# A gated cross-attention and feed-forward block: 2,048 tokens cut into 256, three times 512, and 256

## The diff under test

The units are now 256 tokens, three times 512, and 256, so that a unit of 512 takes the second half of one chunk and the first half of the next. Only the first unit uses direct products. The last unit uses the seven block products with blocks of 128 tokens: each block then fills one PSUM bank with four tiles of 128 columns (before, two groups of two tiles of 256 columns), and is one step for the other engines. S2 is made by VectorE, S1, S3 and S4 by GpSimd at other places; the correction of `out_scale` goes from VectorE to GpSimd; the factor `row_scale` is computed some groups ahead of its use; GpSimd holds back six pieces of W1 until `rstd` of unit 1 is done.

```diff
+UNITS = NC + 1
...
+        def halves_of(c):
+            return [0] if c in (0, UNITS - 1) else both
+
+        def half(c, h):
+            return max(2 * c - 1, 0) + h
...
+        def groups(c):
+            return range(1 if c == UNITS - 1 else Q)
+
+        def width_of(c):
+            return HALF // 2 if c == UNITS - 1 else HALF
+
+        def tiles_in(c, q):
+            return slice(0, KH // 2) if c == UNITS - 1 else slice(2 * q, 2 * q + 2)
...
                 for k in range(KH):
                     if (i, k) in [(0, piece) for piece in ACT_PIECES]:
                         continue
+                    if (i, k) == (1, 2):
+                        pool.wait_ge(rstd_done, 2)
                     nc.gpsimd.tensor_scalar(W1[:, i, k], k1_sb[:, i, k], weight_scale[:, 1:2],
                                             weight_scale[:, 2:3], ALU.mult, ALU.add).then_inc(W1_done, 1)
...
+            correct_out_scale(0)
+            pool.wait_ge(row_scale_done, 2)
+            for k in range(KH // 2):
+                nc.gpsimd.tensor_tensor(S["S1"][:, k], second[:, k], second[:, KH // 2 + k],
+                                        ALU.add).then_inc(S_done["S1"], 1)
...
+                if n is None:
+                    keep_block(r11, "B11", 0)
+                    first_hi(0)
+                    keep_block(r12, "B12", 0)
+                    for name in ("B22", "B21"):
+                        block_hi(name)
+                    difference_hi("T2")
+                    keep_first_product(0)
...
+                    if n == 10:
+                        value_scale(1)
+                    if n == 12:
+                        residual(1)
+                    if n == 13:
+                        normalise(1, both)
+                dve.wait_ge(S_done["S1"], KH // 2)
+                V.tensor_tensor(S["S2"][:], S["S1"][:], W1[:, 0, 0:KH // 2],
+                                ALU.subtract).then_inc(S_done["S2"], KH // 2)
+                split_lo(1)
+                finish_rows(0)
...
+                def block_product(name, weights, features):
+
+                    for u in groups(c):
+                        pe.wait_ge(bank_free[name], pair_count(c, u))
+                        for m, tile in enumerate(range(KH // 2)[tiles_in(c, u)]):
+                            for i, ready in enumerate((operand_hi, operand_lo)):
+                                for k in range(KH // 2):
+                                    if m == 0 and k % 2 == 0:
+                                        pe.wait_ge(ready[features], pair_count(c, k // 2 if n is not None else 0))
+                                    last = nc.tensor.matmul(product_ps(c, name, u)[:, m],
+                                                            weights[:, k, tile * P:(tile + 1) * P],
+                                                            operand[features][i][:, k, 0:width_of(c)],
+                                                            start=(k == 0 and i == 0),
+                                                            stop=(k == KH // 2 - 1 and i == 1))
+                        last.then_inc(product_mm, step_of(c))
...
-            mlp(0, 0, 0, [1])
-            mlp(0, 1, 1, both)
-            for c in range(1, NC):
-                transformed_chunk(c, c + 1 if c + 1 < NC else None)
+            first_unit()
+            for c in range(1, UNITS):
+                transformed_unit(c, c + 1 if c + 1 < UNITS else None)
```

More of the change, by code:

```diff
@@ L26 @@
 Q = KH // 4
-UNIT = 2 * HALF
 N_SCALE = 2.0 ** 6
@@ new lines, in out_tiles, with in_groups, block_ps, product_ps @@
+        def out_tiles(c, name, u):
+            first = half_of(name).start
+            return slice(first + tiles_in(c, u).start, first + tiles_in(c, u).stop)
+        def in_groups(c, names, name, q):
+            return names.index(name) * len(groups(c)) + q
+        def block_ps(c, name, q):
+            return hid[in_groups(c, order, name, q) % NF][:, :].rearrange("p (m n) -> p m n", n=width_of(c))
+        def product_ps(c, name, u):
+            return hid[in_groups(c, products, name, u) % NF][:, :].rearrange("p (m n) -> p m n", n=width_of(c))
@@ L304, in _ @@
                 sp.dma_start(xT_sb[:, c], xT[:, c]).then_inc(xT_in[c], 16)
[L306 to L310, removed]
+            for c in range(UNITS - 1):
+                sp.wait_ge(rows_done, T * c + TB)
+                for h in halves_of(c):
+                    g = half(c, h)
+                    sp.dma_start(out_rows[:, g // HALVES, span([g % HALVES])],
+                                 x_sb[:, g // HALVES, span([g % HALVES])]).then_inc(stored, 16)
+            for t in tiles_of(1):
+                sp.wait_ge(rows_done, T * NC - TB + t - TB + 1)
                 sp.dma_start(out_rows[:, NC - 1, t], x_sb[:, NC - 1, t]).then_inc(stored, 16)
-            sp.wait_ge(stored, 16 * (NC - 1 + T))
+            sp.wait_ge(stored, 16 * (NC * HALVES - 1 + TB))
         @block.gpsimd
@@ L384, in _ @@
             first, second = W1[:, 0], W1[:, 1]
[L385 to L390, removed]
@@ L415, in _ @@
+                if c == 1:
+                    for k in range(KH // 2):
+                        nc.gpsimd.tensor_tensor(S["S4"][:, k], first[:, KH // 2 + k], S["S2"][:, k],
+                                                ALU.subtract).then_inc(S_done["S4"], 1)
+                for name in ("C11", "C21", "C22", "C12") if c + 1 < UNITS else ("C11", "C21", "C22"):
+                    for u in groups(c):
+                        at = slice(None), out_tiles(c, name, u), tokens_of(c, name)
                         pool.wait_ge(total_relu[name], pair_count(c, u))
-                        nc.gpsimd.tensor_tensor(h2[1][at], total[name][:, pair(u)], h2[0][at],
-                                                ALU.subtract).then_inc(out_lo[name], 1)
+                        nc.gpsimd.tensor_tensor(h2[1][at], total[name][group(c, u)], h2[0][at],
+                                                ALU.subtract).then_inc(out_lo[name], step_of(c))
+                    if name == "C11" and c + 1 < UNITS:
+                        correct_out_scale(c + 1)
@@ L419, in _, with root @@
         @block.scalar
         def _(act):
[L421 to L429, removed]
+            def root(r, c):
+                s = span(halves_of(c))
+                act.wait_ge(r.aggregated, c + 1)
+                nc.scalar.activation(r.log[:, s], r.mean_var[:, s, 1], ACT.Ln, bias=eps[:]).then_inc(r.log_done, 1)
+                act.wait_ge(r.log_done, c + 1)
+                nc.scalar.activation(r.guess[:, s], r.log[:, s], ACT.Exp, scale=-0.5).then_inc(r.guess_done, 1)
@@ L449, in split_hi, with first_unit @@
                                          scale=weight_scale[:, 0:1]).then_inc(nT_hi_done[h], 1)
-            def mlp(c, part, next_c, halves):
-                tokens = columns(part)
-                width = tokens.stop - tokens.start
+            def first_unit():
                 for n in range(HB):
                     hi = (h1, h2)[n // KH][0]
[L457 to L460, removed]
+                    act.wait_ge(hidden_mm, n + 1)
+                    nc.scalar.activation(hi[:, n % KH, 0:HALF], bank(n)[:, 0:HALF], ACT.Relu).then_inc(hi_done, 1)
+                    if n == 3:
@@ L481, in difference_hi @@
                 def difference_hi(name):
-                    for q in range(Q):
+                    for q in groups(c):
                         act.wait_ge(diff_done[name], pair_count(c, q))
-                        nc.scalar.activation(operand[name][0][:, pair(q)], diff[name][:, pair(q)],
-                                             ACT.Copy).then_inc(operand_hi[name], 1)
+                        nc.scalar.activation(operand[name][0][group(c, q)], diff[name][group(c, q)],
+                                             ACT.Copy).then_inc(operand_hi[name], step_of(c))
@@ L488, in keep_first_product @@
                 def keep_first_product(u):
                     act.wait_ge(product_mm, product_count(c, "P1", u))
-                    nc.scalar.activation(p1[:, pair(u)], product_ps("P1", u), ACT.Copy).then_inc(p1_done, 1)
+                    nc.scalar.activation(p1[group(c, u)], product_ps(c, "P1", u),
+                                         ACT.Copy).then_inc(p1_done, step_of(c))
                 def split_total(name):
-                    for u in range(Q):
+                    for u in groups(c):
+                        kept = total[name][group(c, u)]
@@ L603, in then, with row_stats, aggregate @@
                 return next(step)
-            def variance(r, c, halves):
-                tiles = range(T)[span(halves)]
-                for t in tiles:
-                    n = then(V.bn_stats(r.stats[:, t], x_sb[:, c, t]))
+            def row_stats(r, c, h):
+                for i, t in enumerate(tiles_of(h)):
+                    n = then(V.bn_stats(r.stats[:, t], x_tile(c, h, i)))
+                return n
+            def aggregate(r, c, n):
```

(198 more changed lines are left out.)

524 lines of the change are left out of this document (221 added, 303 removed).

## What the kernel has to compute

```python
x = x + tanh(g_xattn[0]) * xattn(layernorm(x), ctx, mask, Wq, bq, Wk, bk, Wfc, bfc)
x = x + tanh(g_ffn[0]) * ffn(layernorm(x), k0, k1, k2, s0, s1, s2)

def ffn(x, k0, k1, k2, s0, s1, s2):
    w = lambda k: where(k, 1.0, -1.0)
    h = relu(s0 * concat([x, -x]) @ w(k0)) * 2
    h = relu(s1 * h @ w(k1)) * 2
    return s2 * h @ w(k2)
```

## The kernel as it stood

| what | value |
|---|---|
| time, median of 3 runs | 196.12 us (196.03 to 196.58) |
| profiled execution, its own time | 196.1 us |
| its span | 194.3 us |
| TensorE matmul busy | 188.9 us (97%) |
| VectorE busy | 132.7 us (68%) |
| GpSimd busy | 100.8 us (52%) |
| ScalarE busy | 97.9 us (50%) |
| granted TensorE clock | 1.00 |

### Profiler output for the unedited kernel

One profiled execution on the slowest core, in us unless ns is written; L12 is line 12 of the kernel. 1 busy time (PEld: TensorE's weight loads), 2 busy tenths in 40 slices (PEclk: granted clock), 3 DMA queues, 4 the chain that ended last, 5 costly groups with the idle time before them and its releaser, 6 DMA issues.

```text
span 194.3 us, 4152 instructions
## 1 busy us (share of the span) xinstructions
PE 188.9 (97%) x1629; PEld 165.6 (85%) x1629; DVE 132.7 (68%) x328; ACT 97.9 (50%) x224; POOL 100.8 (52%) x113
## 2 busy tenths in 40 slices
PE   7999999999998999999999999999999999999994
PEld 3978888988986888998899889998898888888883
DVE  1677998768587679946985479937895177443531
ACT  4564641443605288750565289750646379604620
POOL 3577992366653447960264047950355048942640
PEclk9999999999999999999999999999999999999999
DMA  6999400000000020000000110000000110000002
GB/s 191 331 414 409 183 2 3 0 0 5 0 0 3 19 89 5 0 0 3 0 0 3 45 63 3 0 5 2 0 3 0 68 43 0 0 3 0 3 29 79
DMA packets 3907, 9.75 MB, mean 50 GB/s; under 512 B 432, under 2 KB 1328, under 8 KB 3888
## 3 DMA queue, kind: packets, MB, share of 16 engines
q1 hardware_dynamic: 3312, 8.44, 11.4%
q10 hardware_dynamic: 576, 1.05, 1.6%
HBM read 7.39 MB, written 2.10 MB: 49 GB/s over the span
## 4 chain that ended last, share of the span: by engine, by line
PE 93%; DVE 3%; ACT 1%; issue 1%; DVEq 0%
PE hid L1047 38%; PE hid L969 12%; PE aux L1100 11%; PE hid L1035 11%; PE aux L1014 4%; PE aux L892 3%; PE hid L934 3%; PE aux L915 3%; PE aux L1138 2%; PE aux L927 2%; PE hid L1108 1%; DVE x_sb L673 1%; PE aux L1108 1%; DVE xn L686 1%; PE aux L907 1%
## 5 line engine op out<-in xcount | busy, mean ns | idle before, releaser
L416 POOL TENSOR_TENSOR h_lo<-diff_T,h_hi 128x512 f16<-128x512 f32 x18 | 20.9, 1172 | 32.9 <-ACT diff_T L499 32.9
L410 POOL TENSOR_TENSOR T_lo<-diff_T,T_hi 128x512 f16<-128x512 f32 x24 | 27.0, 1158 | 9.6 <-ACT T_hi L485 9.6
L1047 PE MATMUL hid<-T_lo,S 128*128 128x256 f16 x144 | 21.6, 273 | 0.0
L1047 PE MATMUL hid<-T_hi,S 128*128 128x256 f16 x144 | 21.6, 273 | 0.0
L497 ACT ACTIVATE h_hi<-diff_T 128x512 f16<-128x512 f32 x18 | 11.3, 627 | 16.2 <-DVE diff_T L780 16.1
L1035 PE MATMUL hid<-nT_hi,W 128*128 128x256 f16 x96 | 18.3, 273 | 0.0
L1035 PE MATMUL hid<-nT_lo,W 128*128 128x256 f16 x96 | 18.3, 273 | 0.0
L969 PE MATMUL hid<-h_hi,W 128*128 128x256 f16 x128 | 16.6, 273 | 0.0
L969 PE MATMUL hid<-h_lo,W 128*128 128x256 f16 x128 | 16.6, 273 | 0.0
L404 POOL TENSOR_TENSOR h_lo<-r,h_hi 128x512 f16<-128x512 f32 x6 | 6.9, 1157 | 17.3 <-ACT h_hi L505 17.3
L1047 PEld LDWEIGHTS hid<-T_lo,S 128*128 128x128 f16 x144 | 14.1, 98 | 1.6
(11 more groups left out here) (169 smaller groups left out, 451.6 us busy)
## 6 DMA issues: line engine op xcount, KB each, us to landing
k_sb<-k SPq DMA_DIRECT2D x3, 512.0 KB, 9.0
xT_sb<-xT SPq DMA_DIRECT2D x3, 512.0 KB, 13.0
x_sb<-x SPq DMA_DIRECT2D x3, 512.0 KB, 12.2
out<-x_sb SPq DMA_DIRECT2D x3, 512.0 KB, 2.6
xT_sb<-xT SPq DMA_DIRECT2D x2, 256.0 KB, 7.6
out<-x_sb SPq DMA_DIRECT2D x4, 128.0 KB, 1.9
wfc_bfc_sb<-wfc_bfc ACTq DMA_DIRECT2D x1, 384.0 KB, 7.3
wkT_sb<-wkT ACTq DMA_DIRECT2D x1, 256.0 KB, 3.6
```

The costliest lines, as they stand in the source:

```text
L410: nc.gpsimd.tensor_tensor(lo[:, pair(q)], diff[name][:, pair(q)], hi[:, pair(q)], ALU.subtract).then_inc(operand_lo[name], 1)
L416: nc.gpsimd.tensor_tensor(h2[1][at], total[name][:, pair(u)], h2[0][at], ALU.subtract).then_inc(out_lo[name], 1)
L1047: last = nc.tensor.matmul(product_ps(name, u)[:, m], weights[:, k, column:column + P], operand[features][i][:, k], start=(k == 0 and i == ...
```

## Forecast, written ahead of the run

TensorE, busy 97% of the span, was taken to bound the kernel; -1.8 (arithmetic), +0.7 (spacing), +1.5 (last-unit stall) and about 0 (front) gave +0.4 us: 196.5 us, range 194.8 to 200.5.

## Timing with the edit

About level: a run takes 0.25% less time than it did.

The change makes the kernel faster by a quarter of a per cent: 195.79 us (median of 20 runs) against 196.24 us, a ratio of 0.9975 with a 95% interval of 0.9965 to 0.9985. The profiled execution has a span of 193.9 us where it had 194.3 us, at the same granted clock of 1.00.

What follows compares the result with a forecast made beforehand.

Steps and rivals of the forecast that it cites:

- the front: Chain through the normalisation, to hide behind the first 256 tokens: earlier row_scale -0.6 us, held-back weight pieces +0.5 us, about 0.
- holding back six weight pieces: At the front, GpSimd's delayed W1 pieces: may cost 0.5 us.
- The -0.6: At the front, taking row_scale out of the chain through the normalisation: saves about 0.6 us.
- The spacing of the short matmuls: 128-column block-product matmuls in the last unit: 55 to 60 ns each, 0 to 1.4 us above the ideal.
- The wait in the last unit: Second product needs the last block's low half; VectorE done at 7.0 us, TensorE wants it at 5.5: about 1.5 us stall.
- The two together: Last unit: matmul saving -1.8 us, spacing above the ideal +0.7 us, and stall +1.5 us.
- The way to the other side: Last unit: loads fit wholly at 55 ns and blocks arrive in time, so the saving stands: 194.6 us; no separate chance given.
- its own -1.8 us: Last 256 tokens: 288 short matmuls at about 55 ns, 15.8 us, replace 160 long ones, 17.6 us.
- the stated range: Whole kernel's time: 194.8 to 200.5 us around the predicted 196.5 us.

## Afterwards

### Why the prediction was wrong

The forecast was +0.4 us, 196.5 us, slower the likeliest; the kernel became 0.45 us faster (ratio 0.9975, 0.9965 to 0.9985), so the direction was wrong.

**The main cause.** The gain comes from the seam between the direct products and the first unit of 512, and not from the arithmetic, which saves 1.35 us and gives 1.19 us back in a new wait. Before, the second direct unit took 25.38 us for 24.03 us of TensorE's work: TensorE stood ahead of the transposes until VectorE had written the normalised tokens. After, the single direct unit takes 24.46 us, of which 0.23 us are lost at that seam, so 1.12 us are won. The kernel before with nothing but `row_scale` computed two groups earlier and ScalarE's logarithm and exponential put behind its part of group 13 (a direct unit has 16 groups of matmuls ahead of its last layer, 0 to 15) took 195.12 us: its unit takes 24.03 us, and it is faster than the whole change. The writes of the normalised tokens begin 15.47 us after the unit's first layer in the kernel before, and 14.34 us after it both in that kernel and in the changed one. The changed kernel with its last 256 tokens by direct products took 195.93 us, the same as the change within its error: the seven products on narrow blocks contribute some 0.1 us.

**The account** of TensorE's time, in us: matmuls of the two wide layers of 256 tokens, 17.47 (160 of 256 columns) to 16.12 (288 of 128 columns), -1.35; the new wait in the last unit, +1.19; the seam, -1.12; eight score instructions that left the start-up and now stand between the units, +0.85. In sum -0.43, against -0.37 between the first unit's start and the last row, and -0.45 of the medians.

**The step that failed: the front.** The prediction put the seam at -0.6 for the earlier `row_scale` and +0.5 for holding back six weight pieces, and entered it in the sum as about 0. It was -1.12 us.
- The -0.6 was right by itself: the kernel before with that move alone took 195.72 us, its unit 0.60 us less. But the prediction stopped there. In the diff ScalarE's logarithm and exponential also move from ahead of group 13 to behind it, so that VectorE does not wait for that group between the statistics and the normalised tokens. In the kernel before with both moves this brings the other 0.75 us: the writes begin 0.54 us earlier still, and the first two take 1.34 us and not 1.57 us.
- The six pieces of W1 that GpSimd holds back cost nothing that the trace shows. They end at 29.6 us, and TensorE goes on without a gap at 29.09 us, with the last of them needed later in that group.
- The prediction did not see GpSimd beside VectorE. In the kernel before the second write of normalised tokens, 128x256, takes 1,245 ns where the others take 405 ns, and GpSimd's piece of S4 runs from 59.75 us for 1.25 us. With only GpSimd's last three pieces later, the kernel before took 195.28 us, its unit 0.82 us less. The change does not take this away: in the changed kernel GpSimd's pieces of S1 run from 32.86 to 37.43 us, one write takes 1,247 ns, and TensorE's transposes, 1.13 us and not 0.90 us, lose the 0.23 us there. With the two moves undone in the changed kernel the writes begin 0.89 us later, but the sums end at 37.32 us, soon after, and the first two writes take 0.93 us; so that cost only 0.23 us of TensorE's time (196.15 us). The changed kernel with S1 elsewhere was not run, so that the last 0.23 us would come back is not shown.

**A term left out.** The scores of tokens 768 to 1,023 were done in the start-up, where TensorE waits anyway. With the new cut they belong to a later unit, and 8 more score instructions stand between the units, 0.85 us. The start-up grew no shorter for it: the first unit starts at 17.98 us instead of 17.95 us. This went against the change and hid most of the first mistake.

**Two terms with the right mechanism.** The spacing of the short matmuls, forecast at 55 to 60 ns from the lengths of the weight loads, is 56.0 ns. The wait in the last unit, forecast at 1.5 us with VectorE done 7.0 us after the unit's start and TensorE asking after 5.5 us, costs 1.19 us: VectorE is done after 6.6 us, TensorE asks after 5.6 us and stands for 1.0 us. Without that wait (the second product reading a block that is long ready) the kernel took 194.50 us. The two together were forecast at +0.4 us and are -0.16 us. They miss by 0.56 us, the seam by 1.1 us, and the term left out took 0.85 us of that back, so that the small size of the total error is partly luck. The way to the other side, with all of the saving and no wait, was put at 194.6 us; its own -1.8 us gives 194.3 us, and both lie below the stated range.

The Trainium skill, page "TensorE: Matmul & The Clock Gate", section "Back-to-back issue gap", gives about 81 ns for a matmul of 128 columns in a stream with its weight loads. The trace disagrees with it here, 56.0 ns, and by the page's figure the 288 matmuls would have taken some 7 us longer, an estimate from that page.

### What to carry to other kernels

Ahead of a change of tiling, list TensorE's waits and ask for each what a moved statement would bring: here two moved statements (195.12 us) beat a new division of all tokens (195.79 us). When fewer and smaller products take the place of large ones at the end of a kernel, count the chain of the other engines behind the first blocks, because nothing of a later unit fills the gap. Two remedies of one wait don't add up, so undo and apply them both on the old and on the new kernel before one of them is called the cause. And a chain that starts earlier can run into another engine's work that it missed before, so look at what stands beside it after the move as well.

### What the runs showed of the hardware

A matmul with 128 rows and columns of f16 weights of its own takes 56.0 ns at 128 moving columns (12.55 us over 224, in the kernel without the wait in the last unit) and 109.2 ns at 256 (6.99 us over 64), at a granted clock of 1.00, which is 2.4 GHz. The loads last 98 ns each in both cases, so a load's length in the profile is no lower bound of the spacing. The spacing follows the columns nearly fully, which was not certain ahead.

GpSimd can hold up VectorE for the whole of an instruction: one VectorE write of 128x256 f32 from SBUF took 1,245 ns beside a GpSimd operation of 1.25 us, and 405 ns otherwise. The lines of the kernel before, GpSimd's piece and the four writes (duration in ns, least, median and greatest):

```profile
59.75 1.25 POOL L398 TENSOR_TENSOR S<-W,S 128x512 f16<-128x512 f16 x1 [3.84 <-DVE h_lo L713]
...
L686 DVE TENSOR_SCALAR xn<-x_sb,norms_mean_var,norms_guess x4: 404/406/1245, 59.6 to 61.4; 128x256 f32<-128x256 f32 x4
```

With the GpSimd piece moved away the pair took 0.74 us instead of 1.57 us. Very small ones suffer too. In the kernel before four steps on 128x2 elements stand beside GpSimd's weight conversion (19.59 to 27.1 us), and in the kernel after the same steps on 128x4 elements stand in the gap that GpSimd leaves (22.6 to 24.94 us); two of each, from the timelines of VectorE:

```profile
24.07 0.79 DVE L622 TENSOR_TENSOR queries_newton<-queries_guess 128x2 f32<-128x2 f32 x1
24.89 0.72 DVE L624 SCALAR_TENSOR_TENSOR queries_newton<-queries_newton,queries_var_eps 128x2 f32<-128x2 f32 x1
```

```profile
24.29 0.16 DVE L708 TENSOR_TENSOR queries_newton<-queries_guess 128x4 f32<-128x4 f32 x1
24.48 0.16 DVE L710 SCALAR_TENSOR_TENSOR queries_newton<-queries_newton,queries_var_eps 128x4 f32<-128x4 f32 x1
```

Operations of VectorE with one operand in PSUM kept their length: in the kernel before the four of the residual took 1.66 us from 54.86 us on, with GpSimd's piece of 1.16 us at 54.75 us beside the first ones, and two of the same form took 0.88 us at 32.85 us, with GpSimd idle. The Trainium skill, page "SBUF — State Buffer", section "SBUF: two separate sides", calls the port pair that VectorE and GpSimd share an exclusive lock and not a division of bandwidth: a GpSimd operation, or a VectorE operation in a two-port mode or with two inputs in SBUF, holds it for the whole instruction. The 1,245 ns against GpSimd's 1.25 us and the unchanged operations with an operand in PSUM agree with that.
